# The mask of a later tile moves behind the z pass, and POOL does the whole leaky-relu add

## The edit

POOL's second add covers all 1024 columns of its half, and DVE's add of the last 512 columns goes away with its semaphore. In a step of the attention, DVE masks tile t+4 right behind the z pass of tile t+3, where it used to mask tile t+3 in the same step before the z pass. The mask of tile 3 is made ahead of the first step. DVE's loop over tiles 2 to 11 is written out.

```diff
--- before.py
+++ after.py
@@ -56,7 +56,6 @@
     DX = D + 2
     FULL_Q = QUADS - 1
     SPLIT_T = FULL_Q * JQ
-    POOL_COLS = 3 * N // 4
     EARLY_ROWS, LATE_ROWS = slice(0, T - 2), slice(T - 2, T)
     HOTS = 8
 
@@ -263,7 +262,7 @@
         s1_ready = sem("s1_ready"); preloaded = sem("preloaded")
         mask_ready = sem("mask_ready"); z_ready = sem("z_ready"); relu_ready = sem("relu_ready")
         e_max_ready = sem("e_max_ready"); e_ready = sem("e_ready"); probs_ready = sem("probs_ready")
-        e_rest_ready = sem("e_rest_ready"); ones_col = sem("ones_col"); pt_full_ready = sem("pt_full_ready")
+        ones_col = sem("ones_col"); pt_full_ready = sem("pt_full_ready")
         turned = sem("turned"); pt_hi_ready = sem("pt_hi_ready"); pt_lo_ready = sem("pt_lo_ready")
         attn_psum = sem("attn_psum"); rcp_ready = sem("rcp_ready"); x1_ready = sem("x1_ready")
         logits_psum = sem("logits_psum"); gate_psum = sem("gate_psum"); gate_ready = sem("gate_ready")
@@ -430,7 +429,7 @@
                 pool.tensor_tensor(neg_max[:, par:par + 1], e_max[:, par:par + 1], minus_one[:, :], ALU.mult)\
                     .then_inc(neg_max_ready, 1)
                 for half in range(2):
-                    cols = slice(half * N // 2, POOL_COLS if half else N // 2)
+                    cols = slice(half * N // 2, (half + 1) * N // 2)
                     pool.wait_ge(relu_ready, 3 * t + 2 + half)
                     pool.tensor_tensor(z[:, par, cols], z[:, par, cols], relu_part[:, cols], ALU.add)\
                         .then_inc(e_ready, 1)
@@ -549,8 +548,6 @@
             def exponent(t, par, half):
                 cols = slice(half * N // 2, (half + 1) * N // 2)
                 act.wait_ge(e_ready, 2 * t + half + 1)
-                if half == 1:
-                    act.wait_ge(e_rest_ready, t + 1)
                 if half == 0:
                     act.wait_ge(neg_max_ready, t + 1)
                 if not isinstance(t, int) or t > 1:
@@ -890,33 +887,24 @@
                                          row_rcp[:, bass.ds(t, 1)], x_sb[:, bass.ds(t, 1), :],
                                          ALU.mult, ALU.add).then_inc(x1_ready, 1)
 
-            def leaky_rest(t, par):
-
-                vec.wait_ge(relu_ready, 3 * t + 3)
-                vec.tensor_tensor(z[:, par, POOL_COLS:N], z[:, par, POOL_COLS:N], relu_part[:, POOL_COLS:N], ALU.add)\
-                    .then_inc(e_rest_ready, 1)
-
             def attention(t, par, half):
                 static = isinstance(t, int)
                 here = not static or t >= 0
                 following = not static or t + 1 < T
                 ahead = not static or t + 3 < T
-                if following and (not static or t > 0):
-                    leaky_rest(t + 1, 1 - par)
                 if here:
                     rest_turned(t, 2)
                 if not static or t > 0:
                     finish_rows(t - 1, 1 - par)
-                if ahead:
-                    mask(t + 3, 1 - par, half + (3 + par) // 2)
-                    masked(t + 3)
-                if not static or t > 0:
                     vec.wait_ge(x1_ready, t)
                     statistics(t - 1)
                 if following:
                     rest_turned(t + 1, 0)
                 if ahead:
+                    masked(t + 3)
                     spread_s2(t + 3, 1 - par)
+                if not static or t + 4 < T:
+                    mask(t + 4, par, half + 2)
                 if following:
                     rest_turned(t + 1, 1)
 
@@ -943,13 +931,12 @@
             spread_s2(1, 1)
             for t in range(4, 8):
                 rest_value(t)
-            leaky_rest(0, 0)
             mask(2, 0, 1)
             for t in range(8, 12):
                 rest_value(t)
-            leaky_rest(1, 1)
             masked(2)
             spread_s2(2, 0)
+            mask(3, 1, 1)
             rest_value(12)
             rest_turned(0, 0)
             rest_value(13)
@@ -958,10 +945,7 @@
                 rest_value(t)
             for t in range(0, 2):
                 attention(t, t % 2, t // 2)
-            with vec.Fori(1, T // 2 - 2) as k:
-                for par in range(2):
-                    attention(2 * k + par, par, k)
-            for t in range(T - 4, T - 1):
+            for t in range(2, T - 1):
                 attention(t, t % 2, t // 2)
 
             row_moments(1, EARLY_ROWS)
```

## The computation

```python
s1 = Wh1 @ a_w
s2 = Wh2 @ a_w
e = s1[:, None] + s2[None, :] + a_b
e = jnp.where(e >= 0, e, ALPHA * e)
e = jnp.where(adj > 0, e, NEG_BIG)
att = jax.nn.softmax(e, axis=1)
return att @ (h @ fc_w + fc_b)
...
x = x + _L0_gnn_ref(_layernorm(x, axis=-1), adj, ...)
x = x + _L0_ffn_ref(_layernorm(x, axis=-1)[None], ...)[0]
```

## The kernel as it stood

| | before |
|---|---|
| median of 3 runs | 497.96 us (497.81 to 498.07) |
| the profiled execution, its own time | 497.49 us |
| its span | 495.7 us |
| granted TensorE clock, mean | 0.985 |
| PE busy | 464.6 us (94%) |
| DVE busy | 377.4 us (76%) |
| ACT busy | 315.9 us (64%) |
| POOL busy | 226.7 us (46%) |

### Profiler output for the unedited kernel

The page is one execution under the profiler, slowest core; times in us unless marked ns, Lnnn a source line. Parts: engine busy times, 40 slices in busy tenths (PEclk is TensorE's granted clock), DMA queues, the critical chain, the costliest instruction groups (busy, mean ns, idle before and its releaser), DMA issues.

```text
span 495.7 us, 10859 instructions
## 1 busy us (share of the span) xinstructions
PE 464.6 (94%) x3569; PEld 435.8 (88%) x3569; DVE 377.4 (76%) x640; ACT 315.9 (64%) x550; POOL 226.7 (46%) x235
## 2 busy tenths in 40 slices
PE   7599999999999999986999999999999999999992
PEld 7587899888989994976999999999999999999981
DVE  5978799999999763893697878787877777556670
ACT  1566887776868754102676666666666666679980
POOL 2308475554646400086325555555555544456312
PEclk9989999999999999998999999999999999999996
DMA  7406354454539009972112222222222222231000
GB/s 252 168 21 234 129 202 181 169 212 140 241 132 333 2 1 301 350 241 64 44 12 44 43 42 42 42 34 41 43 38 41 39 34 29 38 42 35 15 5 0
DMA packets 28402, 50.52 MB, mean 102 GB/s; under 512 B 3619, under 2 KB 23029, under 8 KB 26325
## 3 DMA queue, kind: packets, MB, share of 16 engines
q1 hardware_dynamic: 20884, 40.83, 23.6%
q0 software_dynamic: 7488, 9.32, 11.6%
HBM read 41.74 MB, written 9.31 MB: 103 GB/s over the span
## 4 chain that ended last, share of the span: by engine, by line
PE 49%; DMA 1%; DVE 1%; issue 1%; ACT 0%; POOLq 0%; POOL 0%; DVEq 0%; ACTq 0%
PE bank L1434 22%; PE bank L1396 18%; PE bank L1413 5%; PE bank L1379 2%; PE bank L1439 2%; DMA out<-y_sb,add_now 1%; DMA x_rows<-xn_dram,gather_now 1%; POOLq L68 0%; DVE h_lo L1139 0%; DVE w_lo L1114 0%; DVE w_lo L1094 0%; DVE h_hi L1137 0%; ACT w_hi L520 0%; POOL x_rows L469 0%; ACT y_sb L736 0%
## 5 line engine op out<-in xcount | busy, mean ns | idle before, releaser
L485 POOL DMA_INDIRECT out<-y_sb,add_now x39 | 71.4, 1832 | 108.2 <-ACT y_sb L736 91.3
L726 ACT ACTIVATE h_full<-bank,b_cols 128x256 f32<-128x256 f32 (+1 forms) x184 | 69.6, 445 | 50.4 <-DVE h_lo L1139 48.3
L520 ACT ACTIVATE w_hi<-w_sb 128x1024 fp32r x76 | 78.1, 1059 | 14.9 <-PE bank L1396 13.0
L1434 PE MATMUL bank<-w_hi,h_hi 128*128 128x256 f32 x304 | 86.6, 285 | 0.9 <-DVE w_lo L1114 0.9
L1434 PE MATMUL bank<-w_lo,h_hi 128*128 128x256 f32 x304 | 86.0, 283 | 0.0
L1434 PE MATMUL bank<-w_hi,h_lo 128*128 128x256 f32 x304 | 85.9, 283 | 0.0
L1396 PE MATMUL bank<-xt_hi,w_hi 128*128 128x256 f32 x256 | 74.4, 291 | 0.0
L435 POOL TENSOR_TENSOR z<-z,relu_part 128x1024 f32<-128x1024 f32 (+1 forms) x32 | 67.6, 2114 | 13.3 <-ACT relu_part L546 13.3
L1396 PE MATMUL bank<-xt_hi,w_lo 128*128 128x256 f32 x256 | 72.9, 285 | 0.0
L1396 PE MATMUL bank<-xt_lo,w_hi 128*128 128x256 f32 x256 | 72.8, 285 | 0.0
L1114 DVE TENSOR_TENSOR w_lo<-w_sb,w_hi 128x1024 fp32r<-128x1024 f32 x44 | 52.0, 1223 | 23.0 <-ACT w_hi L520 22.9
(11 more groups left out here) (205 smaller groups left out, 1076.8 us busy)
## 6 DMA issues: line engine op xcount, KB each, us to landing
adj_sb<-adj SPq DMA_DIRECT2D x16, 1024.0 KB, 4.8
w_sb<-L_ffn_W SPq DMA_DIRECT2D x16, 512.0 KB, 5.6
w_sb<-L_ffn_W SPq DMA_DIRECT2D x8, 1024.0 KB, 12.2
x_sb<-x SPq DMA_DIRECT2D x4, 512.0 KB, 5.8
out<-x_sb SPq DMA_DIRECT2D x4, 512.0 KB, 6.1
xn_dram<-xn SPq DMA_DIRECT2D x4, 512.0 KB, 5.3
x_rows<-xn_dram,gather_now POOLq DMA_INDIRECT x39, 2.9
out<-y_sb,add_now POOLq DMA_INDIRECT x39, 3.9
```

What stands on the lines that cost most here:

```text
L485: pool.indirect_dma_start(out=out, out_offset=bass.IndirectOffsetOnAxis(ap=add_now[:, par, h:h + 1], axis=0), in_=y_sb[:, par, h, :], in_o ...
L520: return act.activation(dst, src, ACT.Copy)
L726: act.activation(h_full[:, b % 2, i * n:(i + 1) * n], h_bank[k][:, i * n:(i + 1) * n], ACT.Relu, bias=b1_cols[:, bass.ds(e * FB + m * b + ...
L1434: mm = pe.matmul(y[:, 0:D], left[:, fb, rows], right[:, fb, :], start=(fb == 0 and right is hi and left is h_hi), stop=False)
```

## A guess before measuring

The prediction took DVE to bound the attention tiles before the change and TensorE after it: 497.96 - 7.4 (10 tiles times 0.74 us) + 0.5 for the start = 491.1 us, range 489.0 to 495.0 us.

## On the chip

The kernel needs nearly the same time, 0.43% more.

The changed kernel took 499.65 us (median of 18 runs, 497.89 to 501.46) where the kernel before took 497.92 us (18 runs, 496.2 to 498.62). The ratio is 1.0043, with an interval of 1.003 to 1.0057: slower by 0.4%.

A forecast was written before the change was run, and what follows sets the result against it.

The forecast's parts named there:

- That DVE sets the pace before the change: In the attention tiles, about 61 to 165 us: DVE sets 8.56 us a tile, TensorE standing 0.49 us for pt_lo.
- That the mask would take about 1.3 us: DVE's mask, moved behind the z pass: near 1.3 us, since POOL has no add until ScalarE makes relu_part, about 1.6 us later.
- That the z pass costs at most 3.37 us beside POOL: DVE's tile in the attention: 6.6 us, or 7.7 us if POOL's second add falls on the z pass, still under 7.82 us.
- TensorE's 7.82 us: TensorE's own pace a tile, read from its transposes at the attention's end (168.35 to 176.17); expected to become the limit.
- the 0.74 us of the sum: Gain a tile in the attention loop once TensorE is the limit; 10 tiles give 7.4 us.
- That the start costs 0.5 us: Start of the attention: the mask of tile 3 now stands ahead of the first pt_lo and may cost 0.5 us.
- The other side named: Attention loop: both passes beside POOL (3.37 and 2.57 us), second-quarter pt_lo behind both; 9.0 us a tile, about 503 us; slower 0.06.

## Afterwards

### Why the prediction was wrong

It forecast 491.1 us and a clear gain; the kernel took 499.65 us, 1.7 us more than before.

**The main cause is the new place of the mask.** With the mask alone put back into its old place, and POOL's whole add and the written-out loop kept, the kernel took 492.33 us, 7.3 us less (6.4 us by the ratios to the kernel before). Behind the z pass, the mask stands ahead of the pt_lo of the second quarter, which TensorE needs next. When the two were only exchanged, with every operation kept, the kernel took 495.47 us: 4.2 us of the 7.3 us are that order inside the loop. Most of the remaining 3.1 us lies at the start, where the mask of tile 3 was moved ahead of the first pt_lo: TensorE waited 1.84 us there instead of 0.88 us, and its granted clock then fell to 0.83 over 10 us. No kernel had the early mask of tile 3 alone.

**That DVE sets the pace before the change: right.** A tile took 8.56 us with TensorE waiting for pt_lo, and with DVE's add moved to POOL and nothing else changed the kernel took 491.98 us, 5.7 us less than before.

**That the mask would take about 1.3 us because POOL has nothing to do behind the z pass: this step failed.** It left POOL's work at the times it had before, although both the z pass and the add were about to move. In the changed kernel POOL's second add is issued during the z pass of every second tile, waits for it, and goes ahead of the mask, which then took 3.39 us. In the other tiles the z pass was issued during POOL's adds and took 4.40 us, with a mask of 1.22 us behind it.

**That the z pass costs at most 3.37 us beside POOL, so that DVE needs 7.7 us and TensorE's 7.82 us become the limit: this step failed too, in kind and not only in size.** It took 3.37 us and 2.57 us as the price of running beside POOL. They are waits for the end of an instruction of POOL plus the plain 2.28 us and 1.22 us; how long the wait is depends on the moment of issue. So the passes must be added: two adds, the z pass and the mask, 2 x 2.39 + 2.28 + 1.22 = 8.28 us by their durations, which overlap a little at their ends. The three kernels with POOL's whole add and a better order all ran at 8.14 to 8.15 us a tile, and none reached 7.82 us. So even the best of these orders would have given 0.4 us a tile and not the 0.74 us of the sum. That they exclude each other is also what the Trainium skill states in SBUF — State Buffer, under "Who interferes with whom": DVE in a mode that uses both ports excludes GpSimd, DVE with two inputs in SBUF excludes a GpSimd instruction that reads SBUF, and "Whoever issues first gets the shared pair for the whole instruction". The traces here agree in the waiting: the z pass ended 2.15 us behind POOL's adds, the mask 1.08 us behind one. In which mode the mask runs they do not show.

**Why a pace of 8.44 us, better than 8.56 us, still made the kernel slower.** Before the change TensorE was behind DVE at the start of the stage and ran its first three tiles at its own pace: the first group of transposes of a tile began at 55.38, 63.20, 71.01 and 78.84 us. After it they began at 55.31, 63.96, 72.12 and 80.42 us, with the slow clock at first and with waits for pt_lo from the third tile on. That is 1.6 us lost; 1.3 us of it came back up to the last transposes (178.58 against 178.35 us). The longer first wait, 1.84 instead of 0.89 us, comes on top: from the end of the wait to the last transposes the stage took 125.51 us against 124.47 us, and with the wait 2.0 us more than before. That this is near the 1.7 us measured is in part chance. In the two profiled executions, 1.5 us apart, the stretch ahead of the wait was 1.8 us shorter after the change, and the one behind the last transposes, whose code is the same, 1.3 us longer. There TensorE waited 3.06 us for gathered rows instead of 2.46 us, and the granted clock from 230 to 240 us was 0.66 instead of 0.83. Whether either goes with the change was not tested.

**That the start costs 0.5 us: too small.** The wait alone was 0.95 us longer, and the lower clock came on top. Putting the mask of tile 3 alone back gained nothing clear of noise (499.17 us), since TensorE then waited 1.77 us one tile later, behind the mask of tile 4.

**The other side named was the right one.** The prediction had both passes beside POOL and pt_lo behind both as its strongest way to slower, with 9.0 us for a tile and 503 us. The mechanism came, at a smaller size: a tile took 8.44 us, and the two passes 5.65 us together instead of the 5.9 us that it feared. They did not both wait in the same tile. The written-out loop is worth 0.24 us a tile by itself (495.18 us alone), and the prediction had no term for it; what it gives beside the moved mask no run shows. The chance of 0.06 for slower was too small.

### What to carry to other kernels

Where a duration comes in two lengths on DVE, subtract the plain length and look whether the rest is the end of a POOL instruction. If so, add up the instructions that exclude each other: their sum is about the least that a tile can take (here 8.28 us by the durations, 8.14 us measured), and the order in which they are issued says who waits. Ahead of such an operation, put the short ones that the busiest engine needs next: here one exchange of two operations was worth 4.2 us of 500. And do not carry the idle time of one engine over into a schedule in which its own work and its partner's have moved.

### What the runs showed of the hardware

- The turns go by the whole instruction, and the engine that waits goes first when the other ends: POOL's e_max, issued at 79.75 us, ended at 80.92 us, just behind the mask that had waited since 77.48 us. In the changed kernel the two engines fell into a pattern of two tiles (mask 3.39, z pass 4.40, mask 1.22, z pass 2.28 us).
- Which operations take part: DVE's z pass (4.40 instead of 2.28 us), its mask (3.39 instead of 1.22 us) and its add of two tiles in SBUF (2.67 instead of 0.71 us); on POOL even e_max, one element in each partition, which took 1.17 us behind a mask instead of 0.19 us. pt_lo, with one input in a PSUM bank, took 0.67 us in the midst of POOL's adds.
- In DVE's loop the mask was followed by 0.31 us of idle time, and the sum into x_sb began 0.29 us behind the start of the reciprocal; written out, it was none and 0.19 us. The kernel gained 2.5 us by that alone (497.68 to 495.18 us). With POOL's whole add it gained nothing that can be measured (0.9885 with the loop, 0.9914 written out, and the intervals overlap).
- In the attention a wait of TensorE of 1.77 to 1.93 us was followed by the lower clock in all four kernels that had one, at the first attention tile in three and at the second in one (transposes of 1.05 or 1.06 instead of 0.60 us); waits of 0.88 to 0.89 us ahead of the first tile were not, in the kernel before and four others.
